# Two instead of four indirect transfers in flight, with the engines' order of work planned anew, in a two-layer transformer with routed experts

## The diff under test

An indirect scatter or gather waited until the transfer four places before it in its kind had landed. Now it waits for the one two places before it. Both sides use the same semaphores. The planner knows the new dependence, and its urgencies (SHIFT, LATE for layer 1, LAST for the last three units) and the spread of the experts' tiles over the attention of later units (SPREAD) have other values, so the order of work on every engine is planned anew. No work is added or taken away.

```diff
-SHIFT = {..., "pv": 0.11, "f": 0.37, "d": 1.34, ...}
+SHIFT = {..., "pv": 0.21, "f": 0.37, "d": 1.32, ...}
...
-LATE = {"d": 0.03, "f": -0.28, "score": 0.02, "rowmax": 0.02, "t": 0.59, "max": 0.24, "g": -0.11, "u": 0.27, "s": -0.66}
-LAST = {"max": -0.05, "r": -0.08, "rr": -0.08, "pv": 0.15, "u": 1.18, "d": 0.25, "score": -0.01, "rowmax": -0.01, "g": -0.13, "bscore": -0.06, "expo": -0.06, "t": 0.29}
+LATE = {"d": 0.03, "f": -0.28, "score": 0.02, "rowmax": 0.02, "t": 0.59, "max": 0.24, "g": -0.08, "u": 0.23, "s": -0.66, "x": 0.07}
+LAST = {"max": -1.22, "r": -0.08, "rr": -0.08, "pv": 0.15, "u": 1.18, "d": 0.41, "score": -0.01, "rowmax": -0.01, "g": -0.13, "bscore": -0.01, "expo": -0.01, "t": 0.82, "x": 0.66, "s": 0.21}
...
-SPREAD = 2.4, 2.1
+SPREAD = 2.5, 2
...
-                    add("POOL", ("r_sc", q, t, c), 1.28, u, [sent[-4], ("rr_pos", q), ...], lag=2.1)
+                    add("POOL", ("r_sc", q, t, c), 1.28, u, [sent[-2], ("rr_pos", q), ...], lag=2.1)
...
-                        add("POOL", ("g_ga", i0, t, k), 1.28, u, [("x_st", q, L) for L in range(NXL)] + [sent[-4], ("g_w",) + n2], lag=2.1)
+                        add("POOL", ("g_ga", i0, t, k), 1.28, u, [("x_st", q, L) for L in range(NXL)] + [sent[-2], ("g_w",) + n2], lag=2.1)
...
                     m = 2 * (t8 % 2) + c
-                    if p or t8 >= 2:
-                        q.wait_ge(s["r_sc", m], 16 * (4 * p + t8 // 2))
+                    if p or t8:
+                        q.wait_ge(s["r_sc", 2 * ((t8 - 1) % 2) + c], 16 * (4 * p + (t8 + 1) // 2))
...
-                    if n >= 2:
-                        q.wait_ge(s["g_ga", 2 * ((n - 2) % 4) + c], 16 * ((n - 2) // 4 + 1))
+                    if n:
+                        q.wait_ge(s["g_ga", 2 * ((n - 1) % 4) + c], 16 * ((n - 1) // 4 + 1))
```

More of the change, by code:

```diff
@@ L55, in wait_ge @@
             self.seen[sem.name] = value
-SHIFT = {"t": -0.11, "s": 1.11, "p": -0.35, "stack": -0.35, "pv": 0.11, "f": 0.37, "d": 1.34, "x": 1.09, "max": -0.38, "r": 0.26, "rr": 0.26, "u": -0.15, "g": -0.9, "bscore": -0.08, "expo": -0.08}
-LATE = {"d": 0.03, "f": -0.28, "score": 0.02, "rowmax": 0.02, "t": 0.59, "max": 0.24, "g": -0.11, "u": 0.27, "s": -0.66}
-LAST = {"max": -0.05, "r": -0.08, "rr": -0.08, "pv": 0.15, "u": 1.18, "d": 0.25, "score": -0.01, "rowmax": -0.01, "g": -0.13, "bscore": -0.06, "expo": -0.06, "t": 0.29}
+SHIFT = {"t": -0.11, "s": 1.11, "p": -0.35, "stack": -0.35, "pv": 0.21, "f": 0.37, "d": 1.32, "x": 1.09, "max": -0.38, "r": 0.26, "rr": 0.26, "u": -0.15, "g": -0.9, "bscore": -0.08, "expo": -0.08}
+LATE = {"d": 0.03, "f": -0.28, "score": 0.02, "rowmax": 0.02, "t": 0.59, "max": 0.24, "g": -0.08, "u": 0.23, "s": -0.66, "x": 0.07}
+LAST = {"max": -1.22, "r": -0.08, "rr": -0.08, "pv": 0.15, "u": 1.18, "d": 0.41, "score": -0.01, "rowmax": -0.01, "g": -0.13, "bscore": -0.01, "expo": -0.01, "t": 0.82, "x": 0.66, "s": 0.21}
 class Plan:
@@ L346, in plan @@
                 for c in range(2):
-                    add("POOL", ("r_sc", q, t, c), 1.28, u, [sent[-4], ("rr_pos", q), ("r_hx", i - (t < NT)), ("c_h", q % 2, 1), ("x_ld", q - 2, NXL - 1)], lag=2.1)
+                    add("POOL", ("r_sc", q, t, c), 1.28, u, [sent[-2], ("rr_pos", q), ("r_hx", i - (t < NT)), ("c_h", q % 2, 1), ("x_ld", q - 2, NXL - 1)], lag=2.1)
                     sent.append(("r_sc", q, t, c))
```

## What the kernel has to compute

```python
h = _layernorm(x) * (1 + ca) + sa
x = x + ga * L0_attn(h)                       # 16 heads, full softmax
h = _layernorm(x) * (1 + cb) + sb
x = x + gb * L0_ffn(h)
...
# L0_ffn
scores = softmax(xt @ gate_w.T)
topk_w, topk_i = top_k(scores, 2)
comb = zeros((T, E)).at[arange(T)[:, None], topk_i].add(topk_w)
for e in range(E):
    y = y + comb[:, e:e+1] * swiglu(xt, w1[e], w2[e], w3[e])
return y + swiglu(x, sw1, sw2, sw3)
...
h = _layernorm(x) * (1 + ca) + sa
x = x + ga * L1_attn(h)                       # 16 heads, causal softmax
h = _layernorm(x) * (1 + cb) + sb
x = x + gb * L1_ffn(h)                        # dense over 8 experts, then comb
```

## The kernel as it stood

| | before |
|---|---|
| median of 3 runs | 1219.76 us |
| profiled execution, own time | 1215.96 us |
| its span in the profile | 1214.2 us |
| mean granted clock of TensorE | 0.927 |
| TensorE busy | 1059.3 us (87%) |
| VectorE busy | 879.7 us (72%) |
| ScalarE busy | 739.7 us (61%) |
| GpSimd busy | 408.3 us (34%) |
| scatters, 64 of them | 63.5 us on GpSimd |
| gathers, 64 of them | 65.6 us on GpSimd |

### Profiler output for the unedited kernel

One profiled execution on the slowest core, in us unless ns is written; L12 is line 12 of the kernel. 1 busy time (PEld: TensorE's weight loads), 2 busy tenths in 40 slices (PEclk: granted clock), 3 DMA queues, 4 the chain that ended last, 5 costly groups with the idle time before them and its releaser, 6 DMA issues.

```text
span 1214.2 us, 22690 instructions
## 1 busy us (share of the span) xinstructions
PE 1059.3 (87%) x8358; PEld 548.5 (45%) x8358; DVE 879.7 (72%) x1796; ACT 739.7 (61%) x1228; POOL 408.3 (34%) x462
## 2 busy tenths in 40 slices
PE   4589888899978988988998969889998889999987
PEld 2122223235534544544554636556665345444455
DVE  3898898988855869775658845766765778777455
ACT  3067868677736646655655635546765667768754
POOL 3000312540251254242263260370215643424353
PEclk8578999989988989997989979989999999999989
DMA  4615442838445746535656537647653243421110
GB/s 140 149 32 140 118 124 75 257 124 230 148 138 146 219 147 188 170 130 148 198 164 175 192 121 210 207 137 209 205 166 97 83 127 98 124 75 56 56 38 18
DMA packets 114846, 169.31 MB, mean 139 GB/s; under 512 B 19272, under 2 KB 79048, under 8 KB 114736
## 3 DMA queue, kind: packets, MB, share of 16 engines
q1 hardware_dynamic: 109424, 156.59, 44.6%
q0 software_dynamic: 4736, 10.49, 2.9%
q10 hardware_dynamic: 576, 0.79, 0.3%
HBM read 109.07 MB, written 58.62 MB: 138 GB/s over the span
## 4 chain that ended last, share of the span: by engine, by line
PE 55%; DVE 18%; DMA 8%; issue 7%; ACT 5%; another core or an unknown queue 4%; SPq 1%; POOL 1%; POOLq 0%; ACTq 0%; DVEq 0%
PE ps L702 11%; DVE nm L871 10%; PE ps L763 8%; PE ps L663 6%; PE ps L685 6%; PE ps L771 5%; PE ps L786 4%; PE ps L779 3%; DMA QS<-d_q 3%; ACT ES L1212 2%; PE ps L730 2%; PE ps L645 2%; DMA DR<-d_r 1%; PE ps L712 1%
## 5 line engine op out<-in xcount | busy, mean ns | idle before, releaser
L871 DVE TENSOR_REDUCE nm<-ps 128x2 f32<-128x1024 f32 (+3 forms) x512 | 508.3, 1018 | 150.7 <-PE ps L669 70.5
L1212 ACT ACTIVATE ES<-ps 128x1024 f32<-128x1024 f32 (+3 forms) x512 | 429.5, 863 | 181.7 <-PE ps L685 83.3
L702 PE MATMUL ps<-ES,VS 128*9 128x512 f32 (+3 forms) x2048 | 235.6, 538 | 5.9 <-issue 4.7
L663 PE MATMUL ps<-KS,QS 48*128 48x512 bf16 (+3 forms) x1024 | 185.9, 369 | 53.5 <-DVE nm L871 19.8
L685 PE MATMUL ps<-QS,KS 51*128 51x512 bf16 (+3 forms) x1024 | 179.8, 356 | 32.8 <-DVE nm L871 11.9
L763 PE MATMUL ps<-hsT,wst 128*128 128x128 f32 x1104 | 158.6, 289 | 8.7 <-issue 4.6
L763 PEld LDWEIGHTS ps<-hsT,wst 128*128 128x128 f32 x1104 | 139.5, 198 | 44.5 <-issue 38.0
L663 PEld LDWEIGHTS ps<-KS,QS 48*128 48x128 bf16 x1024 | 50.3, 95 | 189.5 <-DVE nm L871 60.5
L685 PEld LDWEIGHTS ps<-QS,KS 51*128 51x128 bf16 x1024 | 49.9, 95 | 177.8 <-issue 64.1
L1415 POOL TENSOR_TENSOR ya<-ya,yS 128x512 f32<-128x512 f32 x49 | 62.7, 1279 | 149.4 <-DVE yS L1115 149.4
L771 PE MATMUL ps<-wst,hdx 128*128 128x128 f32 x552 | 88.4, 300 | 7.1 <-DVE hdx L1062 3.6
(11 more groups left out here) (183 smaller groups left out, 1411.4 us busy)
## 6 DMA issues: line engine op xcount, KB each, us to landing
wst<-we SPq DMA_DIRECT2D x92, 576.0 KB
d_u<-US SPq DMA_DIRECT2D x64, 256.0 KB
KS<-d_k SPq DMA_DIRECT2D x64, 192.0 KB, 4.9
QS<-d_q SPq DMA_DIRECT2D x64, 192.0 KB, 5.6
d_q<-sp SPq DMA_DIRECT2D x16, 384.0 KB
d_k<-sp SPq DMA_DIRECT2D x16, 384.0 KB
hs<-d_h SPq DMA_DIRECT2D x20, 256.0 KB, 3.4
d_y<-ys SPq DMA_DIRECT2D x20, 256.0 KB, 5.7
```

Source lines behind the costliest of these rows:

```text
L663: mm = eng.matmul(psum[:, bank[u][a], 0:n], QS[m][r:r + KA, pr, 128 * t:128 * t + 128], KS[m][r:r + KA, pr, 0:n], start=True, stop=i < NB)
L702: mm = eng.matmul(psum[32 * a:32 * a + 9, b, q0:S], VS[i % 3][:, j, 4 * g + a, :], ES[(2 * (NT * (NG * i + g) + j) + a // 2) % NES][:, a % ...
L871: eng.tensor_reduce(nm[f][:, :].rearrange("p (a c) -> p a c", a=2)[:, :, 4 * pr + t], ps2("score", i, f, pr, t)[:, :, 0:n], AX.X, ALU.max, ...
L1212: eng.activation(ES[(2 * n + pp) % NES][:, :, 0:S - q0], ps2("bscore", i, f, g, j, pp)[:, :, 0:S - q0], ACT.Exp, scale=SC1 if i >= NB else ...
```

## Measured

With the change the kernel takes 1172.93 us (median of 10 runs, 1169.18 to 1178.85), beside 1214.99 us for the kernel before in the runs compared with it.

A forecast was written before the change was run, and what follows sets the result against it. It took TensorE, busy 87%, and a chain mostly of matmuls and row maxima as the bound. Of 49 us on an unknown queue 16 us go and 4 us return: 12 us less, 1208 us, range 1188 to 1229 us.

The forecast's parts named there:

- 16 us of stalls saved: In the chain's pieces on an unknown queue: a third of some 49 us is taken away, 16 us.
- two transfers outstanding instead of four: GpSimd's indirect transfers: fewer of a kind in flight should shorten each wait of the compute engines, though not remove them.
- 4 us lost to longer bursts: 4 us given back for late experts and for GpSimd's small operations behind longer waits.
- The reading that the stretches on an unknown queue are real stalls: About 4% of the chain, some 49 us; four pieces, 13.5 us together, in the last scatter burst, 703.5 to 724.4 us.
- queueing behind several transfers in flight: While GpSimd sends every 1.28 us, compute engines seem to wait for something coming through the same transfer engines.
- guess that the engines waited for their instructions: In the scatter bursts, what compute engines wait for through the shared transfer engines is, by its reading, their instructions.
- bursts would be longer by 5 to 15 us: Bursts of 16 scatters, waiting for the last but one, lengthen by some 5 to 15 us; experts' inputs come later by that.
- the rest of the edit only reorders: The edit apart from the waits and the later start of the experts' work only reorders; no size given.
- The hint to the planned spread: Experts' work is planned to start later (2.5 instead of 2.4), and other work of TensorE fills most of it.
- The rival: Stalls stay, GpSimd's waits hold back the next batch's layer norm; eight bursts at about 2.5 us, 1240 us; slower by over 1%: 0.23.

## Review

### Why the prediction went the right way and was far too small

The forecast was 12 us less: 16 us of stalls saved by having two transfers outstanding instead of four, and 4 us lost to longer bursts. The change took 42 us off. That the time fell, as forecast, was luck: the means that the prediction counted on, the waits, gained nothing by themselves, and what gained was given no term.

**The main cause, outright.** The gain comes from the order of work that results once the planner counts on slower bursts of scatters and gathers. It does not come from the waits that leave fewer transfers in flight. With the new order and waits still four places back the ratio to the kernel before was 0.9636; with the old order and waits two places back it was 1.0029. The new order does two things at once: it ends most of the stalls in which the engines stood while GpSimd sent a burst of scatters or gathers, and it keeps the loads of the attention's stacks early. TensorE's idle time shows both. In the table, "issue" is the part of it in which TensorE waited for nothing that the profile shows; where it stood with its inputs ready, in a stall, the time is in this part. "Stacks" is the part that ended with the landing of a stack load (us):

| kernel | ratio | issue | stacks | all idle time of TensorE |
|---|---|---|---|---|
| before | 1 | 31.6 | 15.4 | 154.9 |
| old order, waits two places back | 1.0029 | 1.2 | 47.1 | 169.9 |
| new order, waits four places back | 0.9636 | 9.6 | 8.2 | 118.9 |
| after (new order, waits two back) | 0.9654 | 3.0 | 9.8 | 117.9 |

How the stacks come to be late is seen in the lists. In the kernel before, each burst of 16 scatters stood in GpSimd's list with little or nothing between them, and small pieces that other engines needed stood behind it. In the second burst ScalarE had made the input of such a piece (`p_lo`) by 349.4 us; GpSimd did the piece at 365.4 us, behind the last scatter. The attention's stack loads stood in SyncE's list behind the store of that piece, and behind the load of the scattered rows. SyncE's timeline of the kernel before:

```profile
381.30 0.43 SPq L1470 DMA_DIRECT2D d_k<-sp  x1
...
382.44 0.38 SPq L1545 DMA_DIRECT2D hs<-d_h  x1
...
387.41 0.53 SPq L1482 DMA_DIRECT2D KS<-d_k  x1
387.99 0.41 SPq L1482 DMA_DIRECT2D QS<-d_q  x1
```

There the late piece cost nothing by itself, for the stalls hid it. SyncE stood until 367.96 us at a wait of 18.0 us on an unnamed releaser, sent expert weights until 379 us, and had no more to wait for the piece. TensorE waited 2.15 us for these stacks. With the stalls ended by the waits, and the order the old one, the piece came at 386.0 us, SyncE stood for it, and TensorE waited 12.59 us for the same stacks.

```profile
SPq L1557 <- remote: 18.0, 1, 18.0
```

```profile
395.36 1.04 PE L663 MATMUL ps<-KS,QS 48*128 48x512 bf16 x4 [2.15 <-DMA QS<-d_q]
```

```profile
400.11 1.03 PE L663 MATMUL ps<-KS,QS 48*128 48x512 bf16 x4 [12.59 <-DMA QS<-d_q]
```

After, GpSimd starts the piece at 354.5 us, before the burst begins, and the stack loads go out beside the scatters, before any scattered row is loaded:

```profile
359.78 2.22 SPq L1482 DMA_DIRECT2D KS<-d_k  x1
362.05 0.42 SPq L1482 DMA_DIRECT2D QS<-d_q  x1
...
370.06 0.42 SPq L1482 DMA_DIRECT2D QS<-d_q  x1
```

TensorE thus has attention work beside the burst: in the second burst it was busy for 47.4 of 51 us, where before it was for 12.2 of 22 us. That GpSimd's place and the other lists belong together is in two runs: the new order with eight small pieces of GpSimd set behind their bursts, and waits four back, took 0.9988 of the time before, so the gain was gone; the old order with nine such pieces put into the bursts took 0.9951. Neither half does it alone.

**The reading that the stretches on an unknown queue are real stalls of all engines beside unbroken scatters** was right. They vanished in three ways: with waits two places back (from 101.8 us of waits on ScalarE and VectorE to 0.7 us), with two idle additions of GpSimd after every second transfer and no change of the waits (to none, though the kernel was slower with them, 1.0196), and for the most part with the new order alone (to 21.1 us). The prediction's cause, queueing behind several transfers in flight, is not needed for that, as the additions alone ended the stalls. Its guess that the engines waited for their instructions has the trace against it. Between 703 and 730 us of the kernel before the chain stands still four times, for 13.5 us together, and the queues that carry instructions moved a single transfer, between 718 and 721 us:

```profile
q8 instruction: 1, 0.02, 0.3%
```

**The step that failed first: "two transfers outstanding instead of four" as what saves time.** The prediction took a third of the 49 us of stalls, 16 us, as saved. The waits ended practically all of them and saved nothing: the old order with the waits ran at 1.0029. The 16 us were wrong both ways, too small as stalls removed and too large as time saved. That bursts would be longer by 5 to 15 us was right in the old order (9.3 to 11.7 us longer), but their price, put at 4 us, was in that order as large as all that the end of the stalls gave back: TensorE's idle time with "issue" fell by 30.4 us, and its waits for the stacks rose by 31.7 us. In the new order the bursts, 39.6 to 49.0 us long, are longer by 15.6 to 28.7 us, and the kernel is faster all the same.

**The step that failed second: "the rest of the edit only reorders".** It was given no term, and it is the term that counts: 0.9636 by itself. Its size could not be read from TensorE's waits for the stacks, 15.4 us in the whole kernel before. What the trace of before did show was the lists: GpSimd had needed work behind 16 scatters, SyncE had the next stacks behind that, and so an end of the stalls had to be followed to what each engine would wait for next.

**The hint to the planned spread** (experts' work starting later) led nowhere: all the new constants alone ran at 0.9998, and the old constants with the rest of the change at 0.9679.

**The rival**, that longer bursts hold back what stands behind them in GpSimd's list and give 1240 us, named a real mechanism: with the new order, the bursts made whole and waits two places back, the kernel ran at 1.0206. Two of its parts were wrong. The stalls did not stay (3.4 us of waits on an unnamed releaser), and what SyncE waited for in the second burst was not a layer norm but the shared expert's residual, for 29.9 us. The change avoids this because its planner knew of the longer bursts and put the small pieces between.

**What a burst costs.** Sending takes GpSimd 0.97 us a time, but the chain of the kernel after shows from 3.16 to 7.26 us between the start of a scatter and its landing in the second burst:

```profile
369.91 7.26 DMA d_h<-hx,pos
...
392.85 3.16 DMA d_h<-hx,pos
```

The planner counts 2.1 us behind the sending. On this the Trainium skill, "Perfetto Trace Analysis", section "DMA Instruction — SWDGE (GPSIMD)", says that such an instruction ends in the profile when its last descriptor is written, and not when the data has moved; the trace agrees. "DMA: Bandwidth & Descriptors", section "Anatomy of one DMA — SWDGE (gpsimd) path", of the Trainium skill gives about 2.0 us plus the bytes at 436 GB/s, which for the 64 KB of one scatter is an estimate of 2.15 us. Beside the other traffic of this kernel the trace has 3.16 us and more, so here the measurement decides.

**What stays open.** No run tells apart how much of the 42 us is the end of the stalls and how much the earlier stacks: every edit that ended the stalls also made bursts longer or moved work, and the new order does both. As far as TensorE's idle time goes, 28.6 of the 37 us less are "issue" and 5.6 us are stacks, but in the old order the first was had only with the second made worse. The kernel's two orders differ in many places, and only those of GpSimd's list near the bursts were tried singly.

### What to carry to other kernels

When a dependence gets slower and the order of work is planned with it, ask first what stands behind it in each in-order list, above all in the lists that send transfers: here the order alone gave 3.6%, and the new waits alone nothing. A stall that is taken away gains time only if the work behind it is ready; look for what the engine would wait for next. Short pieces that feed another engine belong between the transfers of a burst, and the loads that depend on them ahead of those that need the whole burst.

### What the runs showed of the hardware

In three of the four bursts of the kernel before, TensorE, ScalarE and VectorE slowed down while GpSimd sent many indirect transfers with only 0.30 us between them, and SyncE stood for 39.7 us in all at waits on the same unnamed releaser, though the transfer engines were far from full: in the stretch from 353 to 368 us of the kernel before, their share was 0.15, TensorE was busy for 4.98 of 15 us, and VectorE for 1.92 us.

```profile
353.00:368.00 15.00, 4.98 (x18) 3.02 (x18) 1.92 (x3) 3.32 (x6) 12.16 (x13) 0.54 0.15 49
```

The first burst had none of it. There waits of 1.99 and 1.10 us for landings and two of GpSimd's own operations stood between the scatters, the transfer engines' share was 0.83, and TensorE was busy for 21.8 of 27 us:

```profile
221.00:248.00 27.00, 21.79 (x144) 5.78 (x139) 25.99 (x29) 19.63 (x23) 18.51 (x18) 0.95 0.83 250
```

The stalls did not begin at once. In the last burst of before, the first of the chain's four pieces on the unknown queue starts at 711.0 us, 7.6 us after the first scatter; in the old order with nine of GpSimd's pieces put between scatters, the first piece (0.41 us) came behind five scatters in a row, and the long one (5.97 us) when the seventh was being sent. Breaking the run, with a wait or with 2 us of GpSimd's own additions after every second transfer, ended them. What the engines wait for in these stretches the profile does not show, and it was not found out here.
